# Products of rounded parts in the down projection, Silu read from the banks, GpSimd work in pieces, and a new order on all engines

### Which function is being tuned?

```python
xn = _layernorm(x)
# mixer, on xr = rmsnorm(xn) * norm1_w
zxbcdt = xr @ in_proj_w.T                     # z (512), u|B|C (512+16+16), dt (8 heads)
xBC = silu(conv4(xBC) + conv_b);  B, C = B/|B|, C/|C|
dt = softplus(dt_raw + dt_bias);  A = exp(A_log)
S = 1 / (1 + dt**2 * A)
w  = S * (w - dt * A * ys + dt * B * u);  ys = ys + dt * w;  o = ys @ C    # 512 steps
h = xn + ((o + D * u) * silu(z)) @ out_proj_w.T
# feed-forward, hn = rmsnorm(h) * norm2_w
ffn = silu(hn @ gate_w.T) * (hn @ up_w.T) @ down_w.T                        # 256 -> 704 -> 256
out = x + (h + ffn) + unit_block(xn)     # 64 units: relu(s * W1 + b1) . W2 + b2, 16 terms each
```

### What was edited?

- The down projection of both batch elements and the output projection of batch 1 become three products of f32r parts. The parts of the weights are made on the chip (`wd_hi`, `wo_hi` on ScalarE, `wd_lo`, `wo_lo` on GpSimd), those of the rows by ScalarE (hi) and by GpSimd (lo, batch 0) or VectorE (lo, batch 1). They lie in the space of tiles that are done with by then.
- The z rows go through Silu straight from PSUM, half a bank job at a time, in place of a copy and a later Silu.
- Row broadcasts (`spread_ratio`, `read_norms`) are made by transposes in place of f32 matmuls.
- The angles are summed in turns, so that the range reduction has fewer operations; Sin takes the factor.
- Batch 1 has its own tiles for step sizes (`dt`, `ell`, `xa`, `xm`).
- `norm2_w` is applied to the transposed rows and no longer to the gate and up weights (`scale_gate_up` is gone).
- The load of the input weights is split into tokens and gates, and `x` of batch 1 is loaded after them; the gate and up weights come in two loads. GpSimd's residual and bias additions come in halves.
- `BANK_JOBS` and all engines' lists are new.

```diff
-    ins = mm(ps[:, 0:DM], rows[:, P * t:P * (t + 1)], wd[:, k], start=(k == 0), stop=(k == FT - 1))
+def ffn_out_high(b, t):
+    ...
+    for n, k in enumerate(INNER_ORDER[b]):
+        if starts:
+            eng.wait_ge(ev["ff_high"][b], n + 1)
+        for w in (wd_hi, wd_lo):
+            mm(ps[:, 0:DM], ff_hi[b][k][:, P * t:P * (t + 1)], w[:, k], start=(n == 0 and w is wd_hi), stop=False)
+def ffn_out_low(b, t):
+    ...
+            eng.wait_ge(ev["ff_low"][b], n + 1)
+        ins = mm(ps[:, 0:DM], ff_lo[b][k][:, P * t:P * (t + 1)], wd_hi[:, k], start=False, stop=(n == FT - 1))
+def inner_high_parts(b, m):      # ScalarE
+    ...
+    act(ff_hi[b][m], src, ACT.Copy).then_inc(ev["ff_high"][b], 1)
+def inner_low_parts(m):          # GpSimd for batch 0, VectorE for batch 1
+    ...
+    tt(ff_lo[1][m], src, ff_hi[1][m].bitcast(F32), ALU.subtract).then_inc(ev["ff_low"][1], 1)
+def gate_silu(b, p):
+    ps = wait_filled(eng, f"z{p}", b)
+    ins = act(zs[b][:, p], ps[:], ACT.Silu)
+    drains(ins, f"z{p}", b)
-        ins = mm(ps[:, P * t:P * (t + 1)], ratio[b][:, t:t + 1].broadcast_to([P, P]), idn[:], start=True, stop=True)
+        ins = tr(ps[:, P * t:P * (t + 1)], ratio[b][:, t:t + 1].broadcast_to([P, P]), idn[:])
 chain(tt(V[:], TH[:], th0[:].unsqueeze(2).broadcast_to([P, NT, W + 1]), ALU.add))
-chain(ts(kk[:], V[:], float(0.5 / np.pi), MAGIC, ALU.mult, ALU.add))
-chain(ts(kk[:], kk[:], MAGIC, None, ALU.subtract))
-chain(stt(V[:], kk[:], -TWO_PI_HI, V[:], ALU.mult, ALU.add))
-chain(stt(V[:], kk[:], -TWO_PI_LO, V[:], ALU.mult, ALU.add))
-ts(V[:], V[:], PI_SAFE, -PI_SAFE, ALU.min, ALU.max).then_inc(ev["rd_done"][b], 1)
+chain(ts(kk[:], V[:], MAGIC, MAGIC, ALU.add, ALU.subtract))
+tt(V[:], V[:], kk[:], ALU.subtract).then_inc(ev["rd_done"][b], 1)
 load_x(0)
-load_x(1)
 load(head_loads, ev["load_head"])
-load(rest_loads, ev["load_rest"])
+load(token_loads, ev["load_tokens"])
 load(small_loads, ev["load_small"])
+load(gate_loads, ev["load_gates"])
+load_x(1)
```

More of the change, by code:

```diff
@@ L104, in sb, with sb_shared @@
             return ctx.enter_context(nc.sbuf_tensor(name, shape, dt))
+        def sb_shared(name, shape, later):
+            with nc.sbuf_tensor(name, shape, F32) as tile:
+                pass
+            return tile, sb(later, shape, F32R)
         def sem(name):
@@ L172, in program @@
         bc_parts = sb("bc_parts", [NBC, T], F32R)
-        uz = [sb(f"uz{b}", [P, 2 * CT, T]) for b in range(BATCH)]
+        uz, uz_parts = zip(*(sb_shared(f"uz{b}", [P, 2 * CT, T], f"uz_parts{b}") for b in range(BATCH)))
         u = [t[:, 0:CT] for t in uz]
@@ L176, in program @@
         ff = [t[:, 0:FULL] for t in uz]
-        ff_last = [sb(f"ff_last{b}", [P, T]) for b in range(BATCH)]
+        ff_last, ff_last_lo = zip(*(sb_shared(f"ff_last{b}", [P, T], f"ff_last_lo{b}") for b in range(BATCH)))
         ssr, nrm, nrme, rec = (small(n, 2 * NT) for n in ("ssr", "nrm", "nrme", "rec"))
-        dt = sb("dt", [P, T])
+        hk = sb("hk", [P, 2, T])
+        gs = sb("gs", [P, 2, T])
+        dt = [sb("dt", [P, T]), gs[:, 1]]
         L = sb("L", [P, NT, W + 1])
@@ L222, in program @@
         yw = sb("yw", [P, 2, CT, W])
+        wd_hi = late[:, 0:FT * DM].rearrange("p (k n) -> p k n", k=FT)
+        wo_hi = late[:, FT * DM:(FT + CT) * DM].rearrange("p (k n) -> p k n", k=CT)
+        sf_rows = SF_hi[:].rearrange("p j c w s -> p (j c w s)")
+        spare_rows = [[tile[:, i].rearrange("p w t -> p (w t)") for i in range(2)] for tile in (X_hi, S_hi)]
+        ff_hi = [[uz_parts[b][:, FULL + i] for i in range(3)] + spare_rows[b] + [sf_rows[:, T * b:T * (b + 1)]]
+                 for b in range(BATCH)]
+        ff_lo = [[uz_parts[b][:, m] for m in range(FULL)] + [ff_last_lo[b][:]] for b in range(BATCH)]
+        zs_hi = [row(t) for t in (V_hi, kk_hi, sn_hi, cn_hi)]
+        zs_lo = uz_parts[BATCH - 1][:, CT:2 * CT]
         sf = sb("sf", [P, T])
-        hk = sb("hk", [P, 2, T])
         unit_sum = sb("unit_sum", [P, T])
-        gs = sb("gs", [P, 2, T])
         hsq = gs[:].rearrange("p a (e d) -> p (a e) d", d=DM)
@@ L262, in program, with first @@
         fill_count = dict.fromkeys(BANK_JOBS, 0)
+        begun = set()
+        def first(what, b):
+            new = (what, b) not in begun
+            begun.add((what, b))
+            return new
         def fills(ins, name, b):
@@ L355, in by_head_free @@
                     eng.wait_ge(ev["sfk_clear"], H // 2 + 1)
[L356 to L360, removed]
+                    eng.wait_ge(ev["wi_lo"], 4 * KC)
+                elif first("by_head", b):
+                    for w in range(NT):
+                        for i in range(2):
+                            wait_filled(eng, f"K{w}{i}", b - 1)
             def outputs_by_head(b, j):
@@ L365, in outputs_by_head @@
                 if b > 0 and j == 0:
-                    wait_filled(eng, f"O{NT - 1}", b - 1)
+                    for w in range(1, NT):
+                        wait_filled(eng, f"O{w}", b - 1)
                 eng.wait_ge(ev["feat_done"][b], j + 1)
@@ L406, in _ @@
             decays_by_head(0)
-            load_gate_up()
+            load_gate_up(0)
+            load_gate_up(1)
             sources_by_head(1)
@@ L537, in gate, with down_low_parts, out_low_parts, gated_low_parts @@
                 wait_drained(eng, f"O{w}", b)
-                if w == 0:
-                    eng.wait_ge(ev["zs_done"][b], 1)
+                if first("gate", b):
+                    for p in range(CT):
+                        wait_drained(eng, f"z{p}", b)
                 pool_tt(zs[b][:, :, at], yw[:, w % 2], zs[b][:, :, at], ALU.mult).then_inc(ev["yg_done"][b], 1)
+            def down_low_parts(k):
+                eng.wait_ge(ev["down_high"], 1)
+                pool_tt(wd_lo[:, k], wd[:, k], wd_hi[:, k].bitcast(F32), ALU.subtract).then_inc(ev["down_low"], 1)
+            def out_low_parts(k):
+                eng.wait_ge(ev["down_high"], 2)
+                if first("out low", 0):
+                    for i in range(2):
+                        wait_filled(eng, f"out{i}", 0)
+                pool_tt(wo_lo[:, k], wo[:, k], wo_hi[:, k].bitcast(F32), ALU.subtract).then_inc(ev["mix_weights"], 1)
+            def gated_low_parts(w):
+                at = slice(W * w, W * (w + 1))
+                eng.wait_ge(ev["mix_high"], w + 1)
+                for p in range(CT):
+                    ins = pool_tt(zs_lo[:, p, at], zs[BATCH - 1][:, p, at], zs_hi[p][:, at].bitcast(F32), ALU.subtract)
+                ins.then_inc(ev["mix_low"], 1)
+            def inner_low_parts(m):
+                eng.wait_ge(ev["ff_high"][0], INNER_ORDER[0].index(m) + 1)
+                src = ff[0][:, m] if m < FULL else ff_last[0][:]
+                pool_tt(ff_lo[0][m], src, ff_hi[0][m].bitcast(F32), ALU.subtract).then_inc(ev["ff_low"][0], 1)
             def hidden_scale(b):
@@ L595, in _ @@
             split_gate_up(1, 0)
+            gate(1, 0)
             hidden_scale(0)
-            gate(1, 0)
+            down_low_parts(0)
+            gated_low_parts(0)
+            out_low_parts(0)
+            down_low_parts(1)
+            down_low_parts(2)
+            out_low_parts(1)
+            down_low_parts(3)
             gate(1, 1)
-            residuals(0)
+            out_low_parts(2)
+            down_low_parts(4)
+            down_low_parts(5)
             gate(1, 2)
-            output_bias(0)
+            out_low_parts(3)
             gate(1, 3)
-            hidden_scale(1)
-            residuals(1)
-            output_bias(1)
+            gated_low_parts(1)
+            gated_low_parts(2)
+            residuals(0, 0)
+            inner_low_parts(0)
+            gated_low_parts(3)
+            output_bias(0, 0)
+            hidden_scale(1)
+            residuals(1, 0)
+            inner_low_parts(2)
+            output_bias(1, 0)
+            inner_low_parts(1)
+            residuals(0, 1)
+            inner_low_parts(3)
+            inner_low_parts(4)
+            inner_low_parts(5)
+            residuals(1, 1)
+            output_bias(1, 1)
+            output_bias(0, 1)
         @block.scalar
@@ L666, in inputs @@
             def inputs(b, k):
-                if b > 0:
-                    wait_filled(eng, f"u{CT - 1}", b - 1)
+                if b > 0 and first("inputs", b):
+                    wait_filled(eng, LAST_PROJECTED[b - 1], b - 1)
                 ps = wait_filled(eng, f"xrT{k}", b)
@@ L802, in hidden_squares @@
             def hidden_squares(b, i):
-                if b > 0:
+                if b > 0 and i == 0:
                     wait_drained(eng, "gv", b - 1)
+                    for m in range(FULL):
+                        wait_drained(eng, f"v{m}", b - 1)
                 wait_drained(eng, f"out{i}", b)
+                if first("hidden squares", b) and b == 0:
+                    wait_drained(eng, "Bs", BATCH - 1)
+                    eng.wait_ge(ev["sums_done"][BATCH - 1], 1)
                 for t in (2 * i, 2 * i + 1):
```

(191 more changed lines are left out.)

650 lines of the change are left out of this document (319 added, 331 removed), and 36 rows, old and new, of the table BANK_JOBS.

### What does the profiler show before the change?

The page is one execution under the profiler, slowest core; times in us unless marked ns, Lnnn a source line. Parts: engine busy times, 40 slices in busy tenths (PEclk is TensorE's granted clock), DMA queues, the critical chain, the costliest instruction groups (busy, mean ns, idle before and its releaser), DMA issues.

```text
span 186.1 us, 2921 instructions; the slowest of 8 cores (180.0 to 186.1 us)
## 1 busy us (share of the span) xinstructions
PE 163.6 (88%) x994; PEld 132.5 (71%) x994; DVE 124.7 (67%) x281; ACT 104.0 (56%) x176; POOL 70.0 (38%) x82
## 2 busy tenths in 40 slices
PE   3549597799983799899898999999999999999994
PEld 1137385668853598689676998888788888888882
DVE  2936899868999969967998297688909450111610
ACT  2047999769969969999615334479423620113100
POOL 8572120267403502777349903800262174000000
PEclk9955899669996579999999999999999999999999
DMA  5862223800555720000564070000000000000032
GB/s 146 217 175 3 2 3 54 271 4 2 91 135 154 238 87 4 4 4 15 93 168 125 0 226 4 0 2 4 2 0 4 0 0 0 0 4 0 0 127 98
DMA packets 25167, 11.45 MB, mean 62 GB/s; under 512 B 17536, under 2 KB 24128, under 8 KB 25152
## 3 DMA queue, kind: packets, MB, share of 16 engines
q1 hardware_dynamic: 23040, 11.00, 23.4%
q10 hardware_dynamic: 2112, 0.26, 0.9%
HBM read 6.53 MB, written 1.05 MB: 41 GB/s over the span
## 4 chain that ended last, share of the span: by engine, by line
PE 54%; DVE 20%; ACT 12%; issue 7%; DMA 4%; SPq 2%; DVEq 0%; ACTq 0%
DVE uz L1107 5%; PE ps_t L1550 4%; DMA idn<-ident 4%; DVE tf_all L1202 4%; PE ps_a L1389 3%; PE ps_a L1550 3%; PE ps_k L1550 3%; PE ps_a L1390 3%; PE ps_a L1397 2%; ACT L790 2%; PE ps_a L1525 2%; PE ps_a L1475 2%; PE ps_k L1525 2%; PE ps_t L1475 2%; PE ps_k L1397 2%
## 5 line engine op out<-in xcount | busy, mean ns | idle before, releaser
L540 POOL TENSOR_TENSOR uz<-yw,uz 128x512 f32<-128x512 f32 x8 | 11.1, 1382 | 31.3 <-DVE yw L1061 31.3
L1389 PE MATMUL ps_a<-xrh,w_hi 128*128 128x512 f32 x34 | 14.8, 435 | 1.0 <-ACT xrh L670 0.7
L1390 PE MATMUL ps_a<-xrh,w_lo 128*128 128x512 f32 x34 | 14.4, 423 | 0.0
L647 ACT ACTIVATE hk<-sf,b1s,w 128x512 f32<-128x512 f32 x16 | 12.7, 811 | 2.9 <-DVE unit_sum L1231 2.9
L1231 DVE SCALAR_TENSOR_TENSOR unit_sum<-hk,w,unit_sum 128x512 f32<-128x512 f32 x15 | 11.8, 787 | 1.2 <-ACT hk L647 1.1
L790 ACT ACT_TABLE_LOAD x9 | 11.5, 1283 | 0.2
L1397 PE MATMUL ps_a<-xrl,w_hi 128*128 128x512 f32 x34 | 11.6, 427 | 0.0
L1389 PE MATMUL ps_t<-xrh,w_hi 128*128 128x512 f32 x20 | 8.5, 426 | 3.4 <-DVE bc L1107 3.4
L1236 DVE TENSOR_TENSOR uz<-ps_k,gs 128x512 f32<-128x512 f32 x2 | 1.4, 692 | 12.9 <-ACT gs L826 12.9
L1389 PE MATMUL ps_k<-xrh,w_hi 128*128 128x512 f32 x18 | 8.0, 445 | 2.1 <-DVE w_lo L982 2.1
L474 POOL TENSOR_TENSOR nrm<-ssr,pos_half 128x8 f32<-128x8 f32 x2 | 3.4, 1682 | 16.1 <-ACT ssr L731 16.1
(11 more groups left out here) (273 smaller groups left out, 480.4 us busy)
## 6 DMA issues: line engine op xcount, KB each, us to landing
rows<-wgu_t SPq DMA_DIRECT2D x1, 1408.0 KB, 6.5
rows<-x SPq DMA_DIRECT2D x4, 256.0 KB, 4.4
TFK<-wi_t SPq DMA_DIRECT2D x1, 1024.0 KB, 10.0
TFK<-tf_all SPq DMA_DIRECT2D x4, 256.0 KB, 3.8
rows<-x SPq DMA_DIRECT2D x2, 512.0 KB, 4.2
wd<-wd_t SPq DMA_DIRECT2D x1, 768.0 KB, 7.3
SFK<-SF SPq DMA_DIRECT2D x12, 64.0 KB, 2.1
TFK<-tf_all SPq DMA_DIRECT2D x4, 192.0 KB, 3.0
```

The costliest lines, as they stand in the source:

```text
L540: pool_tt(zs[b][:, :, at], yw[:, w % 2], zs[b][:, :, at], ALU.mult).then_inc(ev["yg_done"][b], 1)
L647: act(hk[:, r % 2], sf[:], ACT.Relu, bias=b1s[:, r:r + 1], scale=w1[:, r:r + 1]).then_inc(ev["unit_ready"], 1)
L1389: mm(ps[:], w_hi[:, k, at], xrh[:, k], start=(k == 0), stop=False)
L1390: mm(ps[:], w_lo[:, k, at], xrh[:, k], start=False, stop=False)
```

### What were the times without the change?

| what | value |
|---|---|
| time, median of 3 runs | 186.23 us (186.1 to 197.83) |
| span of the profiled execution | 186.1 us, the slowest of 8 cores (180.0 to 186.1) |
| TensorE matmul (PE) busy | 163.6 us (88%), x994 |
| VectorE (DVE) busy | 124.7 us (67%), x281 |
| ScalarE (ACT) busy | 104.0 us (56%), x176 |
| GpSimd (POOL) busy | 70.0 us (38%), x82 |
| chain that ended last, by engine | PE 54%, DVE 20%, ACT 12%, issue 7%, DMA 4% |

### What was expected?

The prediction took TensorE to bound the kernel from about 102 to 183 us. Savings of 9 us led to 177 us, and 2 us given back made 179 us, range 172.5 to 187.5 us.

### Faster or slower?

The kernel now needs 8.7% less time.

| | before | after |
|---|---|---|
| ratio of the times, 95% interval | 1 | 0.9126 (0.9085 to 0.9167) |
| time, median, us | 186.23 | 170.07 (169.36 to 173.26, 4 runs) |
| span of the profiled execution, us | 186.1 | 168.7 |
| TensorE busy, us | 163.6 | 149.6 |
| VectorE, ScalarE, GpSimd busy, us | 124.7, 104.0, 70.0 | 127.1, 110.5, 99.5 |

The change made the kernel 8.7% faster, about 16 us.

What follows compares the result with a forecast made beforehand.

Steps and rivals of the forecast that it cites:

- TensorE bounds the kernel from about 102 us on: From about 102 to 183 us: the chain is nearly all matmuls, so a term taken from TensorE counts in full.
- A down tile falls from 2.59 to 2.1 us: Down projection: eighteen f32r products replace six f32 ones, 4 us less over eight tiles; batch 1's output projection 1.5 us less.
- The way to the other side: Both projections: f32r products of 256 columns cost 0.216 us each, adding 14 us, ending near 195; slower by over 2%: 0.14.
- The last tiles wait for rounding: Last down tiles: they wait for ScalarE then VectorE to round inner rows, some 5.6 us of other TensorE work covering it.
- Broadcasts, range reductions, ScalarE's copies and scalings: Ahead of the projections: broadcasts counted at 1 us, range reductions with ScalarE's copies and weight scalings at 2 us together.
- The load order: First transposes, waiting 7.17 us on the loads: x of batch 1 behind the weights gains 0.5 us.
- New cross waits and bank lists: Every stage: new cross waits and bank lists, with the wait for rounding, give back 2 us.

Runs made afterwards that it cites:

- four small savings together: Changed kernel with z copied and put through Silu later, broadcasts by matmul, the long range reduction and scaled gate and up weights, as before: ratio 0.9302.

### Why the direction was right and the gain was twice what was counted

The main cause is not one part: the kernel became 8.7% faster (ratio 0.9126) because four savings of like size all lie on the path and add up. On die 1 the median spans went from 182.9 to 166.6 us. Putting the plain f32 products back alone cost 5.6 us of that (5.3 at the last matmul's end), the old order of the loads alone 3.8 us, four small savings together 4.4 us; and the new order with all three put back was 3.8 us faster than the kernel before. The sum, 17.6 us, is 1.3 us more than the 16.3 measured, so they hardly help or hinder each other. By the ratios of the slowest cores the parts are 6.7, 3.6, 3.3 and 3.4 us, 17.0 us for 16.3. The products are the largest single part, a third of the whole and by the ratios two fifths.

- **TensorE bounds the kernel from about 102 us on, so its saved time counts in full.** Right. TensorE is busy for 80.8 of the 81 us from 102 to 183 us in the kernel before, and with f32 products back in the changed kernel, everything up to batch 0's output projection stood where it was (78.7 us) and the end came 5.3 us later.
- **A down tile falls from 2.59 to 2.1 us if a product of 256 columns costs half of one of 512; with batch 1's output projection 5.5 us in all.** Right: 2.12 us for a tile, 0.117 us for a product, 5.3 us in all at the last matmul's end. By the ratio of the slowest cores it is 6.7 us; where the other 1.4 us come from stays open.
- **The way to the other side, 0.216 us for each product and 195 us.** It didn't come; the products ran at 0.117 us. The Trainium skill (FP8 and Floating Point Precision, TensorE Precision Notes) puts true FP32 at four passes through the array. By that four passes would be 4 x 0.117 = 0.47 us, an estimate; the trace of before has 0.43 us for one plain product (two records of 0.216), which agrees within a tenth.
- **The last tiles wait for rounding, with 5.6 us of other work to cover it.** Right as to the cover: the last ten pieces of the chain, from 155.97 to 165.80 us and of six tiles, follow each other without a gap.
- **Broadcasts, range reductions, ScalarE's copies and scalings, 3 us together.** Nearly: 4.4 us on die 1 with all four put back, 2.75 us of them before batch 0's output projection. These were counted for a part of their durations; more of that was on the path. One reading was off the other way: a range reduction loses one pass of 0.69 us and two of 0.43, 1.55 us, and not two of 0.71 and one of 0.43.
- **The load order, 0.5 us.** This is the first step that failed, mis-sized by 3 us. The row showed 7.17 us of loading ahead of the first transposes (TensorE itself was idle for 4.07 of them), and I took it that later slack would swallow most of what an earlier start gives. It didn't: with the loads back the first transposes came 2.3 us late and the end 3.7 us late, and in the kernel before, with only its loads changed, 2.4 us at the first transposes were still 2.5 us at the last matmul. The sum had no term for the granted clock, and that is a good part of the 3.7 us: with the loads back it lay at 0.57 of full speed on the slowest core, close to the lower of its two levels (1.2 of 2.4 GHz), from 12 to 22 us, and VectorE, waiting for banks, did 7.3 us of work there and not 9. In a run with the loads back and six matmuls of nothing ahead, cores at 0.66 took 2 us longer from their own first transposes to the norms of batch 0 than cores at 1.00 (20.0 and 18 us). The Trainium skill (TensorE: Matmul & The Clock Gate, What's actually happening) says that the array is throttled by default and that activity releases it. The traces agree in the main: the changed kernel has 1.00 from 12 to 22 us on all cores, behind 0 to 1.8 us without work ahead of the transposes, and the loads back 0.57 to 0.87 behind 0.9 to 4.9 us. The last idle time alone doesn't settle it, as 1.8 us left one core at 1.00 in the changed kernel and 1.35 us went with 0.66 on a core with the six matmuls.
- **New cross waits and bank lists, 2 us given back.** This failed in its sign: the new order, with batch 1's own step rows and the loads and GpSimd work in pieces, is worth 3.8 us on die 1 (3.4 us by the slowest cores), less than 5 by every count. I had read VectorE as full in the front because the chain runs over it, and so gave a new order nothing to win. But from the first kernel to batch 0's output projection VectorE was busy for 25.1 of 29.6 us, and its gaps there were waits for TensorE, which was busy for 28.2 us. The new order with all other parts put back has that stretch in 25.7 us, VectorE busy for 24.8 and TensorE for 24.3: there are fewer matmuls in it, and its first 5 us run at a granted clock of 1.00 and no longer 0.67. Some of the gain is given back: the new order's output projection comes 5.3 us earlier and its end 3.0 us (3.8 on die 1), and behind it TensorE waits 2.3 us for other engines where it waited 0.6 us.

Forecast were 7 us (9 less 2); the loads (+3.2), the order (+5.8) and the small ones (+1.4) make that some 17 us, for 16.3 measured. That the loads and the order were both counted too low is why the time lies outside the stated range.

Open: which of the four small savings carries their 4.4 us, what own step rows give apart from the lists (with the new lists the old rows would need another order, so it wasn't tried), whether the new order gains by its clock or by the work it moves out of the stretch, and how much of a later start is lost where the clock stays up.

### What carries over to other kernels?

A saving on the chain is kept as long as every later stage is full on some engine, and it should be counted so at the start of the kernel as much as at its end, with what the granted clock does after a longer wait: put what the first instruction waits for ahead of every load that is not wanted yet. Being on the chain doesn't make an engine full: take the busy time of every engine over each stage from the windows. Where the one on the chain has gaps, look at which engine it waits for, how full that one is and at what clock. Where many parts change at once, put each back alone and also all of them together: only the last run shows whether the parts add up, and it separates the order of the work from the work.

### What did the runs show of the hardware?

- An f32r product of 256 columns took 0.117 us and one of 512 columns 0.235 us, so three of them (0.35 us) cost less than one plain f32 product of 256 columns (0.43 us). Four f32 broadcasts of 128 columns took 0.99 us as matmuls and 0.35 us as transposes, from the start to the next instruction's.
- The granted clock made the cores of one execution differ: with the old order of the loads and some more matmuls ahead, cores with the clock at 1.00 from 12 to 22 us had spans of 167.7 to 168.1 us and those at 0.66, which also started later, had 171.5 to 174.2 us. Counted from each core's first transposes, the stage up to the norms of batch 0 took 17.8 to 18.4 and 20.0 to 20.1 us. In the kernel before the spans go from 180.0 (mean clock 0.953) to 186.1 us (0.927). The metric is the slowest core, so a clock lost on one core is lost.
- VectorE's additions of the 64 units (two operands of 512 elements in SBUF) took 722 to 1464 ns in the changed kernel, mean 0.96 us, and 0.79 us in the mean in the kernel before. The Trainium skill (SBUF — State Buffer, Who interferes with whom) says that an operation of VectorE with two inputs in SBUF contends with one of GpSimd that reads SBUF. The traces agree in part: with the f32 products back, on core 4, the two additions that stood where GpSimd was idle (96.8 to 107.0 us) took 0.73 and 0.76 us, and the next, started 0.45 us behind one of GpSimd's, took 1.39 us. But it isn't the amount of GpSimd's work that counts: from 86 to 130 us GpSimd had 16.8 us of work there and 37.4 us on core 4 of the changed kernel, and the mean addition took 1.00 us in both. TensorE was busy for 38.4 of the 40.2 us in which the additions stand, so little can have hung on them.

```profile
L1392 DVE SCALAR_TENSOR_TENSOR unit_sum<-hk,w,unit_sum x15: 722/833/1464, 86.9 to 127.1; 128x512 f32<-128x512 f32 x15
```
